# Two-layer graph network on one Trainium2 core: target rows of the last stage gathered per edge tile instead of scattered per node group

## The chip, the cores and the metric

The kernel runs on one core of a Trainium2 chip. The metric is the time of one execution on the device in microseconds; less is better. The tables of the kernel lie in the chip's HBM. The work is done by five engines that run beside each other and wait on semaphores: PE (matrix products and transposes), DVE (vector work), ACT (functions of one input, and copies out of the accumulator memory), POOL (a slower vector engine, which here issues the indirect transfers) and SP, which only issues transfers. Sixteen DMA engines carry out what SP, POOL and ACT issue; SP's and POOL's transfers stand in queues of their own (q1 and q0 in the profile).

## The reference

x has 50,000 rows (nodes) of 256 floats; there are 12,500 edges with a source and a target row each, sorted by target. Targets are drawn as 50000 u^2 with u uniform, so they are dense at low row numbers.

```
h  = relu(layernorm(x))
m  = relu(h[src] + edge_attr)
a  = h + segment_sum(m, dst)
y  = relu(batchnorm(a @ W1 + b1)) @ W2 + b2     # batchnorm over all nodes
g  = relu(graphnorm(layernorm_graph(y)))        # one graph: statistics over all nodes
x1 = x + h + g
h1 = relu(layernorm(x1))
out = x1 + relu(h1 @ W + segment_sum((h1 @ M)[src], dst))
```

## The kernel before

Node rows are worked on in 98 groups of 512 rows (four rows per partition; the last group has 336), edges in 99 tiles of 127 edges; a tile's partition 0 stands for what is carried over from the tile before. There are four stages with a barrier between them.

Stage 1 (from L299) reads x and the edges, sums each tile's messages by target and writes them to `sum_table`, and sums up the products of h from which the batchnorm's statistics are computed. POOL gathers source and target rows of x per tile (L440, L443) and scatters into `id_table`, for every node, the slot of its sum: tile times 128 plus partition, or a number out of bounds for a node without edges. At the end SP loads that table into `ids` in SBUF (L424), behind POOL's memset of its spare columns (L512, semaphore `ids_set`).

Stage 2 (L963 to L1313) computes y. Per group, SP loads x into one of four slots (L975), POOL clears a tile and gathers the sums into it (L1013 to L1020), ACT normalizes (L1052), POOL adds h to x (L1032), DVE adds sum and h, and PE multiplies. SP stores x + h and y into `xy_table` (L982, L989). The first eight groups stay in SBUF. SP also stores a tile of zeros, `blank`, into `x1d_table` once per step (L993); before the first of these it waits for POOL, which clears `blank` in its second step (L992, L1018). On DVE and ACT the batchnorm's factors bnA and bnC are made at the start of the stage; the square root for them (L1117) stands on ACT behind the normalization of the second group.

Stage 3 (L1374 to L1711) makes x1 and h1 @ W. Per group k and step: ACT applies the graph norm (L1501), PE transposes it back (L1671), DVE adds it to x + h (L1559, result `x1r`, eight buffers, semaphore `x1_done`), then statistics and normalization (L1532), transposes (L1685), the product with W (L1697), and DVE adds x1 (L1605, result `orr`, four buffers). SP's queue takes, in each step, the store of x1 of two groups before (L1424), the load of the group ten ahead (L1415; twelve slots, of which the first eight groups are there from stage 2) and the store of `orr` of eight groups before (L1434). All loops of this stage are written out. POOL issues four scatters per group (L1473): each of the four rows per partition goes to its slot in `x1d_table` if the node has one. DVE may write an `x1r` buffer again only when these scatters and the store of x1 have landed (L1555, L1556). After its last scatter POOL waits for all stores of x1 and gathers the source rows of the first eight edge tiles of stage 4 (L1484, "early").

Stage 4 (L1737 on) takes per edge tile the source rows, gathered by POOL from `x1_table` (L1794), and the target rows, loaded by SP from `x1d_table` as 128 rows in one piece (L1782), computes both sides, and scatters the final rows into `out` (L1802).

What orders the work around the change is the program order on SP and POOL, each of which stops at its next wait, and these semaphores:

```
sp.wait_ge(x1_done, k + 1)                         # L1423, then the store of x1
after(dve, x1_out[b], 16 * bused)                  # L1555, group k waits for the store of k - 8
after(dve, xd_out[b], 16 * T * bused)              # L1556, and for its scatters
pool.wait_ge(x1_done, k + 1)                       # L1470, then four scatters
pool.wait_ge(x1_out[s], 16 * (-(-(NG - s) // RU))) # L1481, then the early gathers
```

Of the kernel before, what the change touches and what calls it, by code (L numbers as in the profile page):

```python
# [7 lines left out]
I32 = mybir.dt.int32  # L8
# [4 lines left out]
P = 128  # L13
# [130 lines left out]
def gnn_kernel(nc, x, src, dst, edge_attr, W1, b1, bn_gamma, bn_beta, W2, b2, ln_w, ln_b,  # L144
# [13 lines left out]
    with ExitStack() as ctx:  # L158
# [45 lines left out]
        ids = sb("ids", [P, 4 * UW * T + RU * T], I32)  # L204
# [67 lines left out]
        ids_set = sem("ids_set")  # L272
# [18 lines left out]
        spot_parts = sem("spot_parts")  # L291
        split_loaded = sem("split_loaded")
# [6 lines left out]
        with ExitStack() as scope, nc.Block() as block:  # L299
# [57 lines left out]
            def _(sp):  # L357
# [65 lines left out]
                sp.wait_ge(ids_set, 1)  # L423
                sp.dma_start(ids[:, 0:COLS], id_table.rearrange("(p t) a -> p (t a)", t=COLS)).then_inc(ids_in, 16)  # L424
# [5 lines left out]
            def _(pool):  # L430
# [79 lines left out]
                for s in range(EU):  # L510
                    pool.wait_ge(id_out[s], 16 * (-(-(ET - s) // EU)))
                pool.memset(ids[:, COLS:], NO_ROW).then_inc(ids_set, 1)  # L512
# [83 lines left out]
            def _(dve):  # L596
# [177 lines left out]
                dve.tensor_copy(index[:, :, 1], dst_f[:])  # L774
# [36 lines left out]
                for k in range(2, GU):  # L811
                    group((k, k, 0, GU))
                dve.wait_ge(split_loaded, 32)
# [108 lines left out]
        blank_made = sem("blank_made")  # L922
        slots_clear = sem("slots_clear")
# [16 lines left out]
        with ExitStack() as scope, nc.Block() as block:  # L940
# [12 lines left out]
            blank = sb("blank", [P, CH], scope=scope)  # L953
# [10 lines left out]
            def _(sp):  # L964

                def step(at):
                    if inside(at, NG):
# [28 lines left out]
                sp.wait_ge(slots_clear, 16 * ET)  # L996
                for s in range(AU):
                    sp.wait_ge(y_out[s], 16 * (-(-(NG - s) // AU) - KEPT // AU))
                for s in range(NU):
                    sp.wait_ge(xh_out[s], 16 * (-(-(NG - s) // NU) - KEPT // NU))  # L1000

            @block.gpsimd
            def _(pool):

                def step(at):
                    if inside(at, NG):
# [10 lines left out]
                        if is_int(k) and k == 1:  # L1017
                            pool.memset(blank[:], 0.0).then_inc(blank_made, 1)  # L1018
# [325 lines left out]
        xd_out = [sem(f"xd_out{s}") for s in range(RU)]  # L1344
        slot_set = sem("slot_set")
# [28 lines left out]
        with ExitStack() as scope, nc.Block() as block:  # L1374
# [6 lines left out]
            slot = sb("slot", [P, UW // RU, RU * T], I32, scope=scope)  # L1381
# [17 lines left out]
            def _(sp):  # L1399
# [17 lines left out]
                def step(at):  # L1417
                    two = back(at, 2)
# [20 lines left out]
                for s in range(RU):  # L1439
                    sp.wait_ge(x1_out[s], 16 * (-(-(NG - s) // RU)))  # L1440
                    sp.wait_ge(xd_out[s], 16 * sum(group_shape(k)[1] for k in range(s, NG, RU)))
# [4 lines left out]
            def _(pool):  # L1446
                def set_slots(r, part):

                    first = r * UW + part * RU
                    if is_int(r) and first >= NG:  # L1450
                        return
                    for s in range(RU):
                        after(pool, xd_out[s], 16 * T * (3 * r - 2 + part))
                    pool.nop(nofuse=True)
                    pool.tensor_copy(slot[:, part, :], ids[:, bass.ds(first * T, RU * T)]
                                     ).then_inc(slot_set, 1)

                def step(at):
                    k, u, r, _ = at
                    if u in (3, 11):  # L1460
                        set_slots(r, u // RU + 1)
                    if u == 19:
                        set_slots(r + 1, 0)
                    if not inside(at, NG):
                        return
                    s, _ = ring(at, RU)
                    part = u // RU
                    p, n = group_shape(k)
                    pool.wait_ge(slot_set, 3 * r + 1 + part)
                    pool.wait_ge(x1_done, k + 1)  # L1470
# [7 lines left out]
                set_slots(0, 0)  # L1478
                rounds(pool, step, NG, UW, ALL, 0)
# [7 lines left out]
                pool.wait_ge(early_in, 16 * EARLY)  # L1487

# [484 lines left out]
```

## Time and profile before

| | us |
|---|---|
| median of 3 runs | 2460.32 (2456.42 to 2461.31) |
| the profiled execution | 2453.98 |
| its span, first to last instruction | 2452.3 |
| PE busy | 2358.1 (96%) |
| DVE busy | 2055.0 (84%) |
| ACT busy | 1713.9 (70%) |
| POOL busy | 1709.8 (70%) |
| moved by DMA | 531.73 MB |

By the first transfers of each, stage 2 begins at 439.6 us, stage 3 at about 1626 and stage 4 at 2184.9. The busy times are sums over stages with different limits, so they are to be read by stage. PE's figure holds matmuls that overlap, and an engine's idle time costs nothing unless another one waits for it.

### The profile page before, as it was taken

To read this page: it belongs to the slowest core of one execution; us is meant where nothing else is said; L and a number is where in the kernel's file an instruction comes from. 1 tells how busy PE (TensorE), PEld (TensorE's weight loads), DVE (VectorE), ACT (ScalarE), POOL (GpSimd) and SP (SyncE) were. 2 spreads that over 40 slices of the span, in tenths; PEclk is the share of its full clock that TensorE was granted. 3 is DMA by queue.
4 is the path that set the end of the run, shared out by engine and by line. 5 is a ranking of instruction groups with operands and counts; after the bars stand their busy time and mean duration, and the time that the engine had idled before them with its cause. 6 is when DMAs were issued, how large, how long until landed. Compare 5 with 4: busy or idle time off the path is not lost. (4 is left out here: it accounts for less than half of the span.)

```text
span 2452.3 us, 48776 instructions
## 1 busy us (share of the span) xinstructions
PE 2358.1 (96%) x12271; PEld 2006.8 (82%) x12271; DVE 2055.0 (84%) x5707; ACT 1713.9 (70%) x3449; POOL 1709.8 (70%) x1599
## 2 busy tenths in 40 slices
PE   7999997799999999999999999979999999989997
PEld 6888886588888888888888888858888888969976
DVE  8999997598888888888888888967777777759986
ACT  6999997466666666666666666648888888846654
POOL 5777776577766667667766766627777777747776
PEclk8999999899999999999999999989999999999999
DMA  8999995323444443444344443359999999745553
GB/s 258 283 276 276 279 280 165 121 59 127 157 158 153 156 147 147 164 146 155 145 149 153 155 151 145 146 197 402 410 412 412 413 414 413 273 159 163 172 168 116
DMA packets 242978, 531.73 MB, mean 217 GB/s; under 512 B 53856, under 2 KB 141177, under 8 KB 231442
## 3 DMA queue, kind: packets, MB, share of 16 engines
q1 hardware_dynamic: 182434, 459.36, 50.8%
q0 software_dynamic: 59808, 70.24, 10.2%
q8 instruction: 50, 0.82, 0.1%
q14 instruction: 94, 0.77, 0.1%
q10 hardware_dynamic: 592, 0.54, 0.1%
HBM read 340.23 MB, written 286.84 MB: 256 GB/s over the span
## 5 line engine op out<-in xcount | busy, mean ns | idle before, releaser
L1020 POOL DMA_INDIRECT ar<-sum_table,idx x392 | 461.6, 1178 | 177.6 <-issue 96.2
L1067 ACT ACTIVATE r<-pair,bnC,bnA 128x512 f32<-128x512 f32 x392 | 306.1, 781 | 376.4 <-PE pair L1268 374.1
L1473 POOL DMA_INDIRECT x1d_table<-x1r,slot x392 | 384.1, 980 | 139.4 <-issue 123.3
L1175 DVE CAST rH<-r 128x512 fp32r<-128x512 f32 x392 | 388.1, 990 | 93.4 <-ACT r L1067 93.2
L1697 PE MATMUL pair<-Ws,h1T 128*128 128x256 f32 x1568 | 359.0, 382 | 7.7 <-DVE orr L1605 6.5
L1697 PEld LDWEIGHTS pair<-Ws,h1T 128*128 128x128 f32 x1568 | 289.4, 189 | 52.5 <-issue 13.8
L1284 PE MATMUL bank<-rH,W2h 128*128 128x512 f32 (+1 forms) x784 | 305.2, 389 | 1.8 <-ACT yr L1081 1.8
L1284 PE MATMUL bank<-rL,W2h 128*128 128x512 f32 (+1 forms) x784 | 305.3, 389 | 0.0
L1284 PE MATMUL bank<-rH,W2l 128*128 128x512 f32 (+1 forms) x784 | 304.4, 388 | 0.0
L1184 DVE TENSOR_TENSOR rL<-r,rH 128x512 fp32r<-128x512 f32 x392 | 273.9, 699 | 13.5
L836 PE MATMUL bank<-hr 128*128 128x257 f32 (+1 forms) x1568 | 274.2, 329 | 9.5 <-ACT hr L535 9.4
L836 PEld LDWEIGHTS bank<-hr 128*128 128x128 f32 x1568 | 250.8, 192 | 36.9 <-ACT hr L535 10.1
L1268 PE MATMUL pair<-tH,W1h 128*128 128x512 f32 (+1 forms) x784 | 250.0, 400 | 0.0
L1268 PE MATMUL pair<-tH,W1l 128*128 128x512 f32 (+1 forms) x784 | 241.7, 390 | 0.0
L1268 PE MATMUL pair<-tL,W1h 128*128 128x512 f32 (+1 forms) x784 | 240.9, 388 | 0.0
L1605 DVE SCALAR_TENSOR_TENSOR orr<-pair,x1r 128x1024 f32<-128x1024 f32 x98 | 120.0, 1225 | 137.7 <-DMA out<-orr 75.9
L1032 POOL TENSOR_TENSOR xr<-xr,hr 128x1024 f32<-128x1024 f32 x90 | 220.0, 2445 | 7.1 <-ACT hr L1052 4.9
L1013 POOL MEMSET ar<- 128x1024 f32 x98 | 95.0, 970 | 172.4 <-PE pair L1252 157.0
L1532 ACT ACTIVATE h1r<-x1r,n,r 128x256 f32<-128x256 f32 x392 | 202.7, 594 | 0.0
L535 ACT ACTIVATE hr<-xr,nmr,rstd 128x256 f32<-128x256 f32 x392 | 202.4, 587 | 0.1
L1052 ACT ACTIVATE hr<-xr,nmr,rstd 128x256 f32<-128x256 f32 x360 | 195.6, 595 | 0.0
L1284 PEld LDWEIGHTS bank<-rH,W2h 128*128 128x128 f32 x784 | 147.2, 188 | 32.6 <-ACT yr L1081 2.5
(246 smaller groups left out, 5232.6 us busy)
## 6 DMA issues: line engine op xcount, KB each, us to landing
xr<-in_x SPq DMA_DIRECT2D x186, 512.0 KB, 3.8
xy_kept<-xy_table SPq DMA_DIRECT2D x57, 1024.0 KB, 20.6
x_table<-x1r SPq DMA_DIRECT2D x97, 512.0 KB, 19.8
out<-orr SPq DMA_DIRECT2D x97, 512.0 KB
xy_table<-xr SPq DMA_DIRECT2D x89, 512.0 KB, 2.6
xy_table<-yr SPq DMA_DIRECT2D x89, 512.0 KB, 3.2
xyr<-xy_table SPq DMA_DIRECT2D x32, 1024.0 KB
sum_table<-e_tot SPq DMA_DIRECT2D x99, 128.0 KB
```

The costliest lines, as they stand in the source:

```text
L535: last = act.activation(hr[0:p, h, j, 0:CH], xr[0:p, s, j, :], ACT.Relu, bias=nmr[0:p, bass.ds(k * T + j, 1)], scale=rstd[0:p, bass.ds(k * ...
L836: return pe.matmul(o, a, b, start=False, stop=False, skip_group_check=True)
L1020: pool.indirect_dma_start(ar[0:p, s, j, :], None, sum_table[:, :], bass.IndirectOffsetOnAxis(ap=idx[0:p, s, j:j + 1], axis=0), bounds_chec ...
L1032: pool.tensor_tensor(xbuf(k, s)[0:p, 0:n, :], xbuf(k, s)[0:p, 0:n, :], hr[0:p, h, 0:n, :], ALU.add).then_inc(xh2_done, 1)
L1067: act.activation(r32[:, m, 0:n], z_ps[m][:, 0:n], ACT.Relu, bias=bnC[:, m:m + 1], scale=bnA[:, m:m + 1]).then_inc(r_kept, 1)
L1175: dve.tensor_copy(rH[:, s, m, 0:n], r32[:, m, 0:n]).then_inc(rh_kept, 1)
L1184: dve.tensor_tensor(rL[:, s, m, 0:n], r32[:, m, 0:n], rH[:, s, m, 0:n].bitcast(FP32), ALU.subtract).then_inc(rl_kept, 1)
L1268: last = pe.matmul(z_ps[m][:, 0:n], w[:, c, m * P:(m + 1) * P], t[:, s, c, 0:n], start=i == 0, stop=i == len(parts) - 1)
L1284: last = pe.matmul(y_ps[c][:, 0:n], w[:, m, c * P:(c + 1) * P], t[:, s, m, 0:n], start=m == 0 and i == 0, stop=m == HC - 1 and i == 2)
L1473: pool.indirect_dma_start(x1d_table[:, :], bass.IndirectOffsetOnAxis(ap=slot[0:p, part, s * T + j:s * T + j + 1], axis=0), x1r[0:p, s, j, ...
L1532: last = act.activation(h1r[0:p, f, j, :], x1r[0:p, s, j, :], ACT.Relu, bias=n3[0:p, s, j:j + 1], scale=r3[0:p, s, j:j + 1])
L1697: last = pe.matmul(tile_of(pair[2], j)[0:p, :], h1T[:, s, c, j * p:j * p + p], Ws[:, c, :], start=c == 0, stop=c == KC - 1)
```

## The change

In stage 3 POOL no longer scatters rows of x1 by node group. It goes by edge tile: it reads from a small table, `groups_up`, how far x1 must be (the group of the tile's last target, plus nine; x1_done at that value implies that the store of that group has landed, by the wait at L1555), waits, gathers the 128 target rows of the tile from `x1_table` into one of four buffers, and two tiles later writes this buffer into `x1d_table`. For the last groups SP raises `x1_done` by eight more, in its step 103, once all stores of x1 have landed. The waits of DVE and SP for the scatters go. The zeros that SP wrote into `x1d_table` in stage 2, and POOL's `blank`, go. In their place SP stores x + h of every group into `x1_table` in stage 2, from where stage 3 overwrites it; a slot of x is free when both of its stores have landed. Stage 1 computes `groups_up` on DVE with five small instructions, limits the target index to the last row, and has no spare columns in `ids` to fill.

```diff
@@ stage 1 @@
-        ids = sb("ids", [P, 4 * UW * T + RU * T], I32)
+        ids = sb("ids", [P, COLS], I32)
+        groups_up = sb("groups_up", [1, ET], I32)
...
-                sp.wait_ge(ids_set, 1)
-                sp.dma_start(ids[:, 0:COLS], id_table.rearrange("(p t) a -> p (t a)", t=COLS)).then_inc(ids_in, 16)
+                for s in range(EU):
+                    sp.wait_ge(id_out[s], 16 * (-(-(ET - s) // EU)))
+                sp.dma_start(ids[:], id_table.rearrange("(p t) a -> p (t a)", t=COLS)).then_inc(ids_in, 16)
...
-                for s in range(EU):
-                    pool.wait_ge(id_out[s], 16 * (-(-(ET - s) // EU)))
-                pool.memset(ids[:, COLS:], NO_ROW).then_inc(ids_set, 1)
...
-                dve.tensor_copy(index[:, :, 1], dst_f[:])
+                dve.tensor_scalar(index[:, :, 1], dst_f[:], float(NODES - 1), None, ALU.min)
...
+                dve.memset(groups_up[:, ET - 1:ET], NG - 1)
+                dve.tensor_copy(groups_up[:, 0:ET - 1], prev_last[0:1, 1:ET]).then_inc(groups_listed, 1)
+                dve.wait_ge(groups_listed, 1)
+                dve.tensor_scalar(groups_up[:, 0:ET - 1], groups_up[:, 0:ET - 1], 9, None,
+                                  ALU.logical_shift_right).then_inc(groups_listed, 1)
+                dve.wait_ge(groups_listed, 2)
+                dve.tensor_scalar(groups_up[:], groups_up[:], float(RU + 1), float(RU + NG), ALU.add, ALU.min)
@@ stage 2, SP and POOL @@
-                            after(sp, xh_out[s], 16 * (used - KEPT // NU))
+                            after(sp, xh_out[s], 32 * (used - KEPT // NU))
...
-                    if inside(three, NG) and not stays(three[0]):
+                    if inside(three, NG):
...
+                        sp.dma_start(group_rows(x1_table, k), xbuf(k, s)[0:p, 0:n, :]).then_inc(
+                            rows_kept if stays(k) else xh_out[s], 16)
+                    if inside(three, NG) and not stays(three[0]):
...
-                    if inside(at, ET):
-                        if is_int(at[0]) and at[0] == 0:
-                            sp.wait_ge(blank_made, 1)
-                        sp.dma_start(x1d_table[bass.ds(at[0] * P, P), :], blank[:]).then_inc(slots_clear, 16)
...
-                        if is_int(k) and k == 1:
-                            pool.memset(blank[:], 0.0).then_inc(blank_made, 1)
@@ stage 3, SP @@
+                    if is_int(at[0]) and at[0] == NG + 5:
+                        for s in range(RU):
+                            sp.wait_ge(x1_out[s], 16 * (-(-(NG - s) // RU)))
+                        sp.nop(nofuse=True).then_inc(x1_done, RU)
@@ stage 3, POOL: set_slots and the scatters go @@
-                    for j in range(n):
-                        pool.indirect_dma_start(x1d_table[:, :],
-                                                bass.IndirectOffsetOnAxis(ap=slot[0:p, part, s * T + j:s * T + j + 1], axis=0),
-                                                x1r[0:p, s, j, :], None, bounds_check=ET * P - 1,
-                                                oob_is_err=False).then_inc(xd_out[s], 16)
...
+                def fetch(t):
+
+                    s = t % TU
+                    up = pool.value_load(groups_up[0:1, t:t + 1], min_val=RU + 1, max_val=RU + NG)
+                    pool.wait_ge(x1_done, up)
+                    after(pool, targets_out[s], 16 * (t // TU))
                     pool.nop(nofuse=True)
+                    pool.indirect_dma_start(target_rows[:, s, :], None, x1_table[:, :],
+                                            bass.IndirectOffsetOnAxis(ap=index[:, t, 1:2], axis=0),
+                                            bounds_check=NODES - 1, oob_is_err=False).then_inc(targets_in[s], 16)
+
+                def put(t):
+
+                    s = t % TU
+                    pool.wait_ge(targets_in[s], 16 * (t // TU + 1))
                     pool.nop(nofuse=True)
+                    pool.dma_start(x1d_table[t * P:(t + 1) * P, :], target_rows[:, s, :]).then_inc(targets_out[s], 16)
+
+                for t in range(ET + 2):
+                    if t < ET:
+                        fetch(t)
+                    if t >= 2:
+                        put(t - 2)
...
+                for s in range(TU):
+                    pool.wait_ge(targets_out[s], 16 * (-(-(ET - s) // TU)))
@@ stage 3, DVE @@
-                        after(dve, xd_out[b], 16 * T * bused)
```

## Rows read from the trace of the kernel before

**Rows 1.** The page's 40 slices of the span: DMA share in tenths, GB/s.
```profile
DMA  8999995323444443444344443359999999745553
GB/s 258 283 276 276 279 280 165 121 59 127 157 158 153 156 147 147 164 146 155 145 149 153 155 151 145 146 197 402 410 412 412 413 414 413 273 159 163 172 168 116
```

**Rows 2.** Windows: PE, PEld, DVE, ACT, POOL busy us (count), clock, DMA share, GB/s.
```profile
40.00:400.00 360.00, 357.32 (x1968) 311.25 (x1967) 354.36 (x1875) 354.08 (x895) 273.02 (x265) 1.00 0.89 271
...
1669.00:1757.00 88.00, 88.00 (x542) 80.14 (x541) 68.48 (x204) 78.40 (x153) 67.44 (x71) 1.00 1.02 404
1757.00:2092.00 335.00, 331.12 (x1984) 295.07 (x1983) 253.32 (x745) 287.18 (x559) 251.37 (x264) 1.00 1.03 412
...
500.00:1550.00 1050.00, 1049.32 (x4984) 875.14 (x4983) 918.80 (x1162) 647.34 (x1068) 735.78 (x625) 1.00 0.40 146
```

**Rows 3.** Line L1605 in three stretches of stage 3, and what ended its waits.
```profile
L1605 DVE SCALAR_TENSOR_TENSOR orr<-pair,x1r x18: 1223/1225/1225, 1662.4 to 1750.8; 128x1024 f32<-128x1024 f32 x18
...
L1605 DVE SCALAR_TENSOR_TENSOR orr<-pair,x1r x64: 1223/1225/1226, 1750.8 to 2091.5; 128x1024 f32<-128x1024 f32 x64
...
  DMA out<-orr: 73.5, 54
...
L1605 DVE SCALAR_TENSOR_TENSOR orr<-pair,x1r x13: 1224/1225/1225, 2102.0 to 2164.0; 128x1024 f32<-128x1024 f32 x13
```

**Rows 4.** DMA queues from 1669 to 2092 us: packets, MB, share of 16 engines.
```profile
q1 hardware_dynamic: 34005, 164.83, 95.3%
q0 software_dynamic: 15566, 8.22, 6.7%
```

**Rows 5.** DMA issues, whole span: count, KB each, median us from issue to landing.
```profile
x_table<-x1r SPq DMA_DIRECT2D x97, 512.0 KB, 19.8
...
W1s<-x_table,index POOLq DMA_INDIRECT x16, 4.1
```

**Rows 6.** The same queue view from 1640 to 1669 us.
```profile
q0 software_dynamic: 916, 1.49, 13.6%
```

**Rows 7.** The same queue view from 40 to 400 us, in stage 1.
```profile
q1 hardware_dynamic: 50859, 73.74, 64.4%
q0 software_dynamic: 11320, 23.17, 23.7%
```

**Rows 8.** The page's groups: busy us, mean ns, idle before.
```profile
L1473 POOL DMA_INDIRECT x1d_table<-x1r,slot x392 | 384.1, 980 | 139.4 <-issue 123.3
```

**Rows 9.** Line L460, POOL's one register load from SBUF: ns, start.
```profile
L460 POOLq TENSOR_LOAD <-unsorted x1: 502/502/502, 8.0 to 8.0; - x1
```

**Rows 10.** Timeline, end of stage 3: start us, us, what, idle before it.
```profile
2162.20 1.01 POOL L1484 DMA_INDIRECT W2s<-x_table,index  x1 [0.30 <-issue]
...
2164.03 1.23 DVE L1605 SCALAR_TENSOR_TENSOR orr<-pair,x1r 128x1024 f32<-128x1024 f32 x1 [3.61 <-PE pair L1697]
...
2179.30 1.22 DVE L1605 SCALAR_TENSOR_TENSOR orr<-pair,x1r 84x1024 f32<-84x1024 f32 x1 [3.84 <-PE pair L1697]
...
2184.89 0.34 SPq L1782 DMA_DIRECT2D f_d<-x1d_table  x1
```

**Rows 11.** Timeline, start of stage 2.
```profile
447.75 0.31 POOL L1018 MEMSET blank<- 128x256 f32 x1
...
448.48 0.42 SPq L975 DMA_DIRECT2D xy_kept<-in_x  x1
...
451.14 0.21 DVE L1229 TENSOR_TENSOR small<-vec,small 128x4 f32<-128x4 f32 x1
...
452.41 2.07 ACT L1052 ACTIVATE hr<-xy_kept,nmr,rstd 128x256 f32<-128x256 f32 x4 [7.08 <-DMA xy_kept<-in_x]
...
454.39 0.28 ACT L1117 ACTIVATE small<-small,eps 128x4 f32<-128x4 f32 x1
```

**Rows 12.** Timeline, DVE in stage 1, at the place of the new instructions.
```profile
15.79 0.26 DVE L806 SCALAR_TENSOR_TENSOR parts<-parts 128x99 int32<-128x99 int32 x1
```

**Rows 13.** GB/s in 40 slices of the stretch from 1669 to 1757 us.
```profile
GB/s 422 402 411 386 400 418 383 400 343 400 426 390 375 350 411 420 406 416 389 384 421 382 415 423 408 420 411 411 419 410 403 411 414 418 409 419 395 426 414 400
```

More of the change, by code:

```diff
@@ L271, in gnn_kernel @@
         sum_out = [sem(f"sum_out{s}") for s in range(EU)]
-        ids_set = sem("ids_set")
         ids_in = sem("ids_in")
@@ L291, in gnn_kernel @@
         spot_parts = sem("spot_parts")
+        groups_listed = sem("groups_listed")
         split_loaded = sem("split_loaded")
@@ L921, in gnn_kernel @@
         xh_out = [sem(f"xh_out{s}") for s in range(NU)]
-        blank_made = sem("blank_made")
-        slots_clear = sem("slots_clear")
+        rows_kept = sem("rows_kept")
         a2_clear = sem("a2_clear")
@@ L952, in gnn_kernel @@
             yr = sb("yr", [P, AU, KC, GC], scope=scope)
-            blank = sb("blank", [P, CH], scope=scope)
             idx = sb("idx2", [P, AU, T], I32, scope=scope)
@@ L989, in step @@
                         sp.dma_start(y_part(group_block(xy_table, k))[:, :, 0:n], yr[:, s, :, 0:n]).then_inc(y_out[s], 16)
-                    if inside(at, ET):
-                        if is_int(at[0]) and at[0] == 0:
-                            sp.wait_ge(blank_made, 1)
-                        sp.dma_start(x1d_table[bass.ds(at[0] * P, P), :], blank[:]).then_inc(slots_clear, 16)
                 rounds(sp, step, WHOLE - 2, NU, NPEEL, NG - WHOLE + 2 + 6)
-                sp.wait_ge(slots_clear, 16 * ET)
                 for s in range(AU):
@@ L999, in _ @@
                 for s in range(NU):
-                    sp.wait_ge(xh_out[s], 16 * (-(-(NG - s) // NU) - KEPT // NU))
+                    sp.wait_ge(xh_out[s], 32 * (-(-(NG - s) // NU) - KEPT // NU))
+                sp.wait_ge(rows_kept, 16 * KEPT)
             @block.gpsimd
@@ L1343, in gnn_kernel @@
         o_out = [sem(f"o_out{s}") for s in range(OL)]
-        xd_out = [sem(f"xd_out{s}") for s in range(RU)]
-        slot_set = sem("slot_set")
+        TU = 4
+        targets_in = [sem(f"targets_in{s}") for s in range(TU)]
+        targets_out = [sem(f"targets_out{s}") for s in range(TU)]
         g_done = sem("g_done")
@@ L1380, in gnn_kernel @@
             orr = sb("orr", [P, OL, T, CH], scope=scope)
-            slot = sb("slot", [P, UW // RU, RU * T], I32, scope=scope)
+            target_rows = sb("target_rows", [P, TU, CH], scope=scope)
             st6 = sb("st6_3", [P, RU, T, 6], scope=scope)
@@ L1438, in _ @@
                 rounds(sp, step, WHOLE - LEAD, UW, ALL, LEAD + NG - WHOLE + 9)
-                for s in range(RU):
-                    sp.wait_ge(x1_out[s], 16 * (-(-(NG - s) // RU)))
-                    sp.wait_ge(xd_out[s], 16 * sum(group_shape(k)[1] for k in range(s, NG, RU)))
                 for s in range(OL):
@@ L1446, in _ @@
             def _(pool):
[L1447 to L1453, printed above, removed]
-                    pool.nop(nofuse=True)
-                    pool.tensor_copy(slot[:, part, :], ids[:, bass.ds(first * T, RU * T)]
-                                     ).then_inc(slot_set, 1)
@@ L1458, in step @@
[L1458 to L1470, printed above, removed]
-                    pool.nop(nofuse=True)
-                    for j in range(n):
-                        pool.indirect_dma_start(x1d_table[:, :],
-                                                bass.IndirectOffsetOnAxis(ap=slot[0:p, part, s * T + j:s * T + j + 1], axis=0),
-                                                x1r[0:p, s, j, :], None, bounds_check=ET * P - 1,
-                                                oob_is_err=False).then_inc(xd_out[s], 16)
@@ L1478, in _ @@
-                set_slots(0, 0)
-                rounds(pool, step, NG, UW, ALL, 0)
+                def fetch(t):
[3 more added lines that the diff above has]
+                    after(pool, targets_out[s], 16 * (t // TU))
+                    pool.nop(nofuse=True)
+                    pool.indirect_dma_start(target_rows[:, s, :], None, x1_table[:, :],
+                                            bass.IndirectOffsetOnAxis(ap=index[:, t, 1:2], axis=0),
+                                            bounds_check=NODES - 1, oob_is_err=False).then_inc(targets_in[s], 16)
```

## The prediction

> **What bounds the kernel now.** I read the busy and DMA lines of the page by slices, then windows by stage, because one share over the span would mix four stages with different limits. DMA is nearly full in stage 1 (slices 0 to 6), at three to four tenths in stage 2, full at some 412 GB/s in stage 3 (slices 27 to 33), and half used in stage 4 [rows 1]. The windows say what stands against that: in stage 1 PE and DVE work 354 to 357 of 360 us, in stage 2 PE works 1049.32 of 1050 us, and in stage 3 PE is also busy, but the DMA share reads 1.02 to 1.03 [rows 2]. So in stage 3 two limits lie close together, and its pace tells which holds. One result per group leaves DVE at L1605. Eighteen of them from 1662.4 to 1750.8 are 5.20 us apart (88.4 / 17); the next 64, to 2091.5, are 5.41 us apart (340.7 / 63), and there DVE waits 73.5 us for out<-orr, a store that must free its buffer; once the loads are over, the pace is 5.17 us again (62.0 / 12) [rows 3]. 5.2 us is what PE needs; 5.41 us is what the DMA engines need. A group moves 2 MiB by plain DMA (1 MiB in, 0.5 MiB of x1 out, 0.5 MiB of results out). The SP queue's 164.83 MB took 95.3% of 423 us, 2.45 us per MB, so 2.10 MB cost 5.1 us; the scatters, on the POOL queue, took 6.7% on top [rows 4]. A store of x1 lands 19.8 us after its issue [rows 5]: the queue is full, not slow. I conclude that from 1640 to about 2092 stage 3 ends when its DMA work is done, and every microsecond of engine time added there is one of time.
>
> **Stage 3, DMA.** The change takes the row scatters away. Their queue, q0, was busy 13.6% of 29 us and 6.7% of 423 us, 3.9 + 28.3 = 32 us [rows 4, 6]. It adds, for each of 99 edge tiles, a gather of 128 rows of 1 KB and a write of as much, 0.131 MB each. From the drawn dst, 90 tiles become ready while DMA is still full (tile 89 needs 89 groups; the groups near node 0 hold ten tiles each, the last ones half a tile). Neither price is in the trace of before, so I bound both. Below: a tile moves at the big transfers' 2.45 us per MB, 0.32 us for each half. Above: q0 in stage 1, nearly all such gathers in a busy DMA, took 23.7% of 360 us for 23.17 MB, 3.68 us per MB or 0.48 us per tile; q1 there, many of its rows 1 KB or shorter, took 64.4% for 73.74 MB, 0.41 us [rows 7]. I take 0.40 for the gather, midway, since dst is sorted and half of the gathers of that row are of random src; and 0.36 for the write, midway too. 90 x 0.76 = 68 us, less 32: **+36 us**. Bounds: 90 x 0.64 - 32 = +26, and 90 x 0.95 - 32 = +53, the upper one with the write at 0.47, a little above its row since it is issued by POOL. Nothing hides this while DMA is full; were there room, it would cost nothing (a rival below). DVE also loses its wait for the scatters, but no such wait shows, so that is 0.
>
> The Trainium skill (HBM Reference, Access) says that a core streaming alone can reach about 425 GB/s, bounded by its 16 DMA engines. The trace holds 412 over the long stretch, so by it about 3% would be left (the second rival).
>
> **Stage 3, POOL.** It loses 392 scatters of 980 ns, 384 us [rows 8], and gets 99 gathers, 99 puts, and 99 register loads at 0.50 us [rows 9]. A gather to an idle queue takes 1.01 us and the next follows 0.30 us later; a put I bound by what SP needs for such an issue, 0.34 us, and by POOL's 1.01 [rows 10], and take as 1.0, the row of its own engine. That is about 3.1 us per tile, 310 us in a stage of 500: POOL falls behind where tiles are dense and catches up by the middle. Nobody waits for it there, since it no longer holds x1r.
>
> **The tail of stage 3.** Here POOL does come last. Five tiles (94 to 98) have targets in the last eight groups. Their x1_done value is given by SP only at its step 103, behind the out store of group 94, so behind that group's L1605, which ends at 2164.03 + 1.23 = 2165.3 [rows 10]. In program order then follow 5 gathers and 7 puts (92 and 93 are queued behind gather 94) at 1.31 us and four register loads at 0.5: 15.7 + 2.0 = 17.7 us, to 2183.0. Then the 8 early gathers, which now run at 2153 to 2163, quite covered: the last starts at 2183.0 + 7 x 1.31 = 2192.2 and lands 4.1 us later [rows 5], 2196.3. Stage 4's first DMA is now at 2184.9, 4.4 us after the last result left DVE (2179.30 + 1.22) [rows 10]; of these 4.4 I leave 1.5, an estimate, for the change of stage alone, so it comes at 2197.8: **+13 us**. With puts at 0.34 it is +8 (7 x 0.67 less); with one landing more exposed, +16. SP's new wait at step 103 holds up the out stores of groups 95 to 97, but the last x1 store is issued four steps before it, some 20 us: 0.
>
> **Stage 2.** Two things. First, its start. SP issues a zero row store before the second x load, and waits for POOL's blank, made at 447.75; so the second load goes out at 448.48, ACT stands 7.08 us for it until 452.41, and the square root for bnA (L1117), behind it on ACT, starts at 454.39 although its input was ready at 451.14 + 0.21 [rows 11]. Without blank ACT is free by then: 454.39 - 451.5, about **-2.5 us**, as all of PE's work follows from it. It is at least 0, and at most -3.0. Second, the steady state. SP loses 99 stores of 128 KB and gets 98 of up to 512 KB (x1_table is filled here once): 51 - 13 = 38 MB more, 93 us of DMA time at 2.45 us per MB, in a stage whose DMA share is 0.40 over 1050 us, with PE never idle [rows 2]. The x load of a slot now waits for two stores; with four slots and some 12 us per group (1186 us for 98 of them) I count it 0. If that cover were gone, 1.3 us (0.524 MB) in each of 86 groups would be the price, +110 us; PE's 1049 of 1050 speaks against it.
>
> **Stage 1.** Five tiny DVE instructions more, two of them behind semaphores. DVE is full, so they count: a neighbour of that kind takes 0.26 us [rows 12]; five of them, pipelined but for two waits, **+0.7 us**, at most 1.3. The clamp of the index takes the place of a copy; SP's new wait for id_out is for scatters that POOL had waited for anyway: 0. Stage 4 reads the same table with the same instructions: 0.
>
> **Sum.** +36 + 13 - 2.5 + 0.7 = **+47 us**. The profiled execution took 2453.98 us (span 2452.3), 6.3 under the median 2460.32 of the three runs; the sum gives 2501 against the one, 2507.5 against the other. I predict 2505. A measurement here tells 0.2%, 5 us, from no change.
>
> **Rivals.**
> *Stage 3 isn't bound by DMA work but by the SP queue's order* (7%): out stores stand 20 us in SP's own queue [rows 5], four buffers at 5.2 us; transfers of another queue slip in between, and without the scatters the pace falls back to PE's 5.20: 63 x 0.21 = -13, with -2.5 + 0.7 and a tail of 8 to 13: 2453 to 2458, faster or the same. It decides if the added 0.76 us per tile finds gaps. Against it: DMA shares of 1.02 for 420 us [rows 2].
> *DMA has a little room left* (12%): in 2.2 us slices of the early stage the rate touches 426 GB/s [rows 13], against 412 on average [rows 2]. If denser queues let the engines hold 426, 3.4% more, each MB costs 0.08 us less; for the some 190 MB of the full stretch that is -15, to about 2490. Against it: the rate stays at 412 for 335 us while the queue is never empty. (The Trainium skill, HBM Reference, as above, has this ceiling; the trace sides against it so far.)
> *Round trips hold POOL up* (3%): a put waits for its gather and stands two tiles back. If a gather took the 19.8 us of the x1 stores to land, a tile would take some 10 us, 99 of them 1050 us from 1669 on, and stage 4 would start over 500 us late: near 3000. It decides from 5 us per tile. The landing of 4.1 us on POOL's own queue [rows 5], taken when DMA was less full, says 3.1. The Trainium skill (DMA: Bandwidth & Descriptors, Queues, rings and completion order) has each engine take turns between queues packet by packet, which would keep POOL's transfers out of SP's backlog; no row of before shows that.
>
> **How the numbers follow.** Forecast 78%, rivals 7, 12 and 3. The bounds together give +32 (26 + 8 - 3 + 0.7) to +70 (53 + 16 + 0.7), 2486 to 2530 over both bases; the second rival reaches 2490. I take 2480 to 2528. Faster 4% and the same 5%: the first rival, and a part of low ends together; slower 91%.
>
> **What would show it.** DVE's L1605 some 5.7 us apart in the middle of stage 3 with longer waits for out<-orr, DMA share still 1.02 and GB/s about 410; q0 busy some 68 us instead of 32 before the loads end; POOL's early gathers behind the last out store, and stage 4's first load some 50 us later than now, about 13 of it after the last out store; ACT's 7.08 us wait at the start of stage 2 gone, with PE's full pace there unchanged. I am wrong if L1605's pace stays at 5.4 or less, if GB/s rises clearly over 413, if POOL waits for landings over most of the stage, or if PE shows gaps in stage 2.

## The result and the profile after

The changed kernel takes 2500.28 us (median of 8 runs, 2496.28 to 2503.27) beside 2456.38 us for the kernel before on the same chip (8 runs): a ratio of 1.0176, with an interval of 1.0165 to 1.0188. It is slower by 1.8%, inside the range and 5 us under the 2505 that was forecast. Its profiled execution took 2503.04 us, 49.1 more than the one of before. The spans divide so (starts of the first transfers of a stage and of line L1599, which was L1605 before):

| stretch | before | after | difference | forecast |
|---|---|---|---|---|
| stage 1, to the first load of stage 2 | 439.6 | 446.6 | +7.0 | +0.7 |
| from there to the 18th result of stage 3 | 1211.2 | 1213.8 | +2.6 | -2.5 |
| the next 64 results | 346.0 | 367.6 | +21.6 | +36 |
| the last 16 results | 82.5 | 82.5 | 0 | 0 |
| last result to stage 4's first load | 5.6 | 23.6 | +18.0 | +13 |
| stage 4 | 267.4 | 267.2 | -0.2 | 0 |

Every cost sits where it was expected but two, and none has the size that was given to it. That the sum came out right to 2 us in the profile is luck: a stage 3 cheaper by 14 us met 16 us more elsewhere.

**Stage 3.** Line L1599 of the kernel after, in the two stretches that answer to [rows 3]; after each, what ended its waits (us, times):

```profile
L1599 DVE SCALAR_TENSOR_TENSOR orr<-pair,x1r x18: 1223/1225/1226, 1671.9 to 1760.4; 128x1024 f32<-128x1024 f32 x18
its engine sat idle before it (us, times) until:
  PE pair L1691: 21.6, 18
...
L1599 DVE SCALAR_TENSOR_TENSOR orr<-pair,x1r x65: 1223/1224/1226, 1760.4 to 2128.0; 128x1024 f32<-128x1024 f32 x65
its engine sat idle before it (us, times) until:
  DMA out<-orr: 94.6, 53
```

For the first 18 results PE sets the pace (88.5 / 17 = 5.21 us; `pair` in the line is the name of PE's output tile). For the next 64 it is 367.6 / 64 = 5.74, and the wait for the store of `orr` has grown from the 73.5 us of [rows 3] (74.8 with one result more, as here) to 94.6 us, nearly as much as the stretch. The windows of the kernel after, as [rows 2], show DMA still full, at a rate somewhat above the 412 GB/s of before:

```profile
1680.00:1766.00 86.00, 86.00 (x529) 78.37 (x528) 67.00 (x201) 76.40 (x149) 30.98 (x38) 1.00 1.02 413
1766.00:2128.00 362.00, 340.10 (x2024) 300.88 (x2023) 256.89 (x757) 292.63 (x569) 110.13 (x137) 1.00 1.02 417
```

The DMA queues of the kernel after over the full stretch, 1649 to 2128 us (packets, MB, share of 16 engines), and its issues there (KB each, median us to landing):

```profile
q1 hardware_dynamic: 36054, 175.59, 89.5%
q0 software_dynamic: 8352, 22.82, 12.0%
...
x_table<-x1r SPq DMA_DIRECT2D x87, 512.0 KB, 20.9
...
x1d_table<-target_rows POOLq DMA_DIRECT2D x86, 128.0 KB, 7.1
target_rows<-x_table,index POOLq DMA_INDIRECT x88, 7.3
```

POOL's queue q0 takes 12.0% of 479 us, 57.5 us, for 88 gathers and 86 puts: 0.66 us for a gather with its put (a pair, from here on), where the forecast had 0.76 and its lower bound 0.64. POOL's transfers land in 7 us while the x1 stores on SP's queue take 20.9.

The two queues over the same 64 results, before (1750.8 to 2096.8 us) and after (1760.4 to 2128.0):

```profile
q1 hardware_dynamic: 28331, 136.29, 96.1%
q0 software_dynamic: 12695, 5.70, 6.0%
```

```profile
q1 hardware_dynamic: 27776, 134.31, 88.9%
q0 software_dynamic: 6815, 18.62, 12.7%
```

q0 grew from 20.8 us (6.0% of 346.0) to 46.7 (12.7% of 367.6). SP's queue alone takes 332.5 us before and 326.8 after, about the 333 us that PE needs for 64 results, so there is no room for what POOL's queue adds.

POOL's gathers from 1766 to 2050 us, with the idle time before them and what ended it:

```profile
L1457 POOL DMA_INDIRECT target_rows<-x_table,index x60 | 62.0, 1034 | 179.2 <-DMA x1d_table<-target_rows 142.0 <-DVE x1r L1553 27.0 <-issue 10.2
```

Half of these 284 us POOL waited for one of its own puts to land.

**The tail.** POOL's last work in stage 3 of the kernel after and the last result (timeline: start, us, what, idle before it), then the drain that ends POOL's stage (the views of lines L1376 after and L1374 before: ns, start), and SP's first load of stage 4:

```profile
2197.93 1.03 POOL L1457 DMA_INDIRECT target_rows<-x_table,index  x1 [18.38 <-SPq L1423]
...
2210.48 1.22 DVE L1599 SCALAR_TENSOR_TENSOR orr<-pair,x1r 84x1024 f32<-84x1024 f32 x1 [3.84 <-PE pair L1691]
...
2211.60 0.54 POOL L1466 DMA_DIRECT2D x1d_table<-target_rows  x1 [2.98 <-DMA target_rows<-x_table,index]
2212.69 1.08 POOL L1477 DMA_INDIRECT W1s<-x_table,index  x1 [0.55 <-issue]
...
2221.90 0.99 POOL L1477 DMA_INDIRECT W2s<-x_table,index  x1 [0.30 <-issue]
```

```profile
L1376 POOLq DRAIN  x1: 8232/8232/8232, 2224.9 to 2224.9; - x1
...
L1374 POOLq DRAIN  x1: 3964/3964/3964, 2165.1 to 2165.1; - x1
```

```profile
2234.13 0.81 SPq L1776 DMA_DIRECT2D f_d<-x1d_table  x2
```

POOL stands 18.38 us until SP's raise of `x1_done`; its next gather starts 1.5 us after the result of group 94 is made (2195.2 + 1.2 = 2196.4). From there the chain runs as forecast: five gathers and their puts to 2212.69 (16.3 us after 2196.4, forecast 17.7), early gathers to 2222.9, landed by 2224.9. What the forecast did not have is the drain of 8.23 us behind it. In the kernel before it was 3.96 us long at 2165.1, while results were still being made.

**The start of stage 2.** ACT at that place in the kernel after (timeline), and the granted clock of PE there (windows, columns as in [rows 2]):

```profile
451.46 4.04 ACT L1053 ACTIVATE hr<-xy_kept,nmr,rstd 128x256 f32<-128x256 f32 x8 [3.95 <-DMA xy_kept<-in_x]
462.30 0.30 ACT L1118 ACTIVATE small<-small,eps 128x4 f32<-128x4 f32 x1 [6.80 <-DVE small L1228]
```

```profile
449.00:452.60 3.60, 3.60 (x6) 1.49 (x5) 0.00 (x0) 1.14 (x3) 2.68 (x4) 0.53 1.02 401
...
456.00:473.10 17.10, 11.30 (x49) 10.38 (x48) 5.83 (x16) 2.47 (x5) 8.04 (x10) 0.50 0.10 30
```

The wait of 7.08 us for the second x load [rows 11] is gone: ACT has done both groups by 455.5 and then stands 6.80 us for DVE's input of the square root. That input comes while PE runs at the lower of its two levels, 1.2 GHz (0.50; 0.53 over a window that begins a little before the fall), in two stretches; in the 3.2 us before the first of them it had worked 0.78 us. That the clock makes it late is shown further down, by an execution of the same stage 2 at the full clock. The square root stands 15.7 us behind the stage's first load (462.30 - 446.6), where before it stood 14.8 behind (454.39 - 439.6).

### The profile page after: what moved, and what is told of

Same layout as the page of the kernel before. It is cut to its first block and busy times, and to the rows that moved or that the text cites. A ratio compares the mean times of both kernels' runs of the same rounds, so it can differ in the third digit from the quotient of the medians.

```text
span 2501.3 us, 48523 instructions
## 1 busy us (share of the span) xinstructions
PE 2375.6 (95%) x12271; PEld 2013.9 (81%) x12271; DVE 2062.5 (82%) x5711; ACT 1714.9 (69%) x3449; POOL 1489.2 (60%) x1390
## 5 line engine op out<-in xcount | busy, mean ns | idle before, releaser
L1457 POOL DMA_INDIRECT target_rows<-x_table,index x99 | 102.3, 1033 | 442.8 <-DVE x1r L1553 225.4
L1599 DVE SCALAR_TENSOR_TENSOR orr<-pair,x1r 128x1024 f32<-128x1024 f32 x98 | 120.0, 1224 | 159.6 <-DMA out<-orr 95.7
```

## The experiments

All of them are edits of the changed kernel unless another one is named; ratios are to the kernel before.

**The late release.** SP raises `x1_done` for the last five tiles three steps earlier:

```diff
-                    if is_int(at[0]) and at[0] == NG + 5:
+                    if is_int(at[0]) and at[0] == NG + 2:
```

> Only change against the changed kernel: SP raises x1_done for the last five tiles in its step 100 instead of 103. Theory (the tail hangs on POOL: last five tiles, eight early gathers, then POOL's DRAIN of 8.2 us, 23.6 us in all from the last L1599 to stage 4's first load): the release comes three steps of 5.1 us earlier, less some 3 us for the landing of the last x1 store, so stage 4 starts 12 to 15 us earlier after the last L1599, at 9 to 12 us instead of 23.6, and the time is about 2487. Rival (the stage's end is set by the last out store and the landing of what DMA still holds): the distance stays near 23 us and the time near 2500.

2486.25 us, ratio 1.0109 (1.0088 to 1.0129): 14 us come back. POOL's drain and SP's first load of stage 4 in this kernel:

```profile
L1376 POOLq DRAIN  x1: 8232/8232/8232, 2205.4 to 2205.4; - x1
```

```profile
2201.55 1.00 POOL L1477 DMA_INDIRECT W2s<-x_table,index  x1 [0.30 <-issue]
...
2214.70 0.81 SPq L1776 DMA_DIRECT2D f_d<-x1d_table  x2
```

The last result starts at 2205.85 here, so stage 4 follows 8.9 us later instead of 23.6. The drain is as long as in the changed kernel and starts when the last result does. The place of the release made 14.7 of the 18.0 us by which the tail had grown.

**The price of a put.** Each of the first 88 puts is made twice, the second time into a table that nobody reads:

```diff
+                    if t < 88:
+                        pool.dma_start(x1d_copy[t * P:(t + 1) * P, :], target_rows[:, s, :]).then_inc(targets_out[s], 16)
```

> Against the changed kernel: each of the first 88 puts is issued a second time, into a table that nobody reads. Theory (stage 3 ends when its DMA work is done; a put costs 32 packets of 159 ns on 16 engines, 0.32 us): 88 x 0.32 = +28 us in stage 3, time about 2528, pace of L1599 in the middle about 6.0 us instead of 5.74. Rival one (tile traffic slips into gaps, the loss comes from POOL's round trips or waits): under +8 us. Rival two (a put of 1 KB rows costs 0.36 to 0.47 us as forecast): +32 to +41.

2527.35 us, ratio 1.0279 (1.0256 to 1.0301), 27 us above the changed kernel, although stage 2 begins 5.4 us earlier in its profile (at 441.2 us). Line L1602, its L1599, in the middle of stage 3, with what ended its waits, and the queues in the same stretch:

```profile
L1602 DVE SCALAR_TENSOR_TENSOR orr<-pair,x1r x65: 1223/1224/1226, 1754.7 to 2151.2; 128x1024 f32<-128x1024 f32 x65
...
  DMA out<-orr: 131.1, 60
```

```profile
q1 hardware_dynamic: 28235, 136.24, 83.8%
q0 software_dynamic: 10368, 28.33, 18.0%
```

The 64 results take 396.5 us, 29 more, and the wait for the store is 36 us longer. 71 of the second puts fall into this stretch: q0 takes 71.4 us of it instead of 46.7, 24.7 more, and SP's queue moves 1.9 MB more than in the changed kernel, 4.7 us at 2.43 us per MB. Together these are the 29 us: DMA work in this stretch is paid in full.

**The five small instructions.** They stand behind stage 2's work on DVE instead of in stage 1:

```diff
-                dve.memset(groups_up[:, ET - 1:ET], NG - 1)
...
+                dve.memset(groups_up[:, ET - 1:ET], NG - 1)
```

> Against the changed kernel: the five small DVE instructions that make groups_up move from the start of stage 1 to the end of DVE's work in stage 2. Theory (stage 1 runs 7 us longer in the profile since these instructions shift DVE against POOL, so that DVE's two TENSOR_SCALAR per tile meet POOL's issue of a gather and take 0.47 and 0.41 us instead of 0.28): stage 1 is 5 to 8 us shorter, its TENSOR_SCALAR back at 0.28 us, time about 2494. Rival one (the longer TENSOR_SCALAR come and go from run to run, whatever the code): no change in the median, within 2 us. Rival two (the buffers' places in SBUF, which this does not change, cause it): stage 1 stays 7 us longer.

2495.80 us, ratio 1.0143 (1.0123 to 1.0162): 4.5 us less than the changed kernel, six times what the forecast gave these instructions. It was run again, with the changed kernel itself beside it on the same chip, with the five instructions put alone into the kernel before, and together with the early release:

> The changed kernel unaltered, beside the next three on the same chip. If the length of stage 1 comes and goes from run to run with the same program, its profile may show either form (TENSOR_SCALAR of e_sel at 0.28 or at 0.45 to 0.47 us; second stage from 440 or from 446 us) and its times spread by 7 us. If it belongs to the program, the long form shows again: second stage from 446 us. Time 2500, stage 4's first load 23.6 us after the last L1599.

> The changed kernel with groups_up made at the end of stage 2, as before, now in five rounds beside the unaltered one. Theory (the five DVE instructions at the start of stage 1 put DVE and POOL into the slow relation for the whole stage): 4 to 8 us under the unaltered one in the median, short form of stage 1 in the profile. Rival (chance from run to run): within 2 us of the unaltered one.

> The kernel before, with the five DVE instructions that make groups_up (nobody reads it) and its buffer put into stage 1, and nothing else. Theory (these instructions make stage 1 long): stage 1 longer by 5 to 8 us, time 2461 to 2465. Forecast on record: +0.7 us for the instructions themselves. Rival (chance, or other parts of the change such as the index clamp and POOL's shorter end): within 2 us of before in the median.

> Both cheaper forms together: release at SP's step 100 and groups_up at the end of stage 2. If the two add up: 14 us from the tail and some 4 from stage 1, about 2482; what is left over before, 24 us, is then the DMA work of stage 3 (+22) and a tail 3 us longer than before.

The changed kernel again took 2500.27 us (1.0172), with the move 2494.21 (1.0155, 1.0141 to 1.0169); the kernel before with the five instructions 2462.90 beside 2458.57 (1.0019, 1.0010 to 1.0028); both edits together 2482.30 (1.0095, 1.0080 to 1.0111). So the instructions cost 4 to 6 us in stage 1, in the kernel before as in the changed one. The groups of DVE and POOL from 100 to 380 us show how. Before:

```profile
L684 DVE TENSOR_SCALAR e_sel<-e_bc,carry_key 128x128 f32<-128x128 int32 x69 | 19.3, 279 | 0.0
```

```profile
L440 POOL DMA_INDIRECT e_s<-in_x,index x70 | 72.7, 1038 | 21.4 <-issue 21.4
```

After:

```profile
L683 DVE TENSOR_SCALAR e_sel<-e_bc,carry_key 128x128 f32<-128x128 int32 x69 | 32.4, 469 | 0.0
```

```profile
L442 POOL DMA_INDIRECT e_s<-in_x,index x68 | 79.7, 1172 | 20.7 <-issue 20.7
```

The kernel before with the five instructions, and the changed kernel with them moved:

```profile
L686 DVE TENSOR_SCALAR e_sel<-e_bc,carry_key 128x128 f32<-128x128 int32 x69 | 32.1, 465 | 0.0
...
L451 POOL DMA_INDIRECT id_table<-index,spot x69 | 78.4, 1137 | 21.0 <-issue 21.0
```

```profile
L682 DVE TENSOR_SCALAR e_sel<-e_bc,carry_key 128x128 f32<-128x128 int32 x70 | 19.6, 280 | 0.0
```

An instruction that nobody changed takes 469 ns instead of 279, once per tile, over the whole stage, and one of POOL's transfers grows too: the gather of source rows in the changed kernel (1172 for 1038), the scatter into `id_table` in the kernel before with the five instructions (1137 for 1056; there the gather stays at 1037). The five instructions themselves are over by 24 us of the span. With them in stage 1 five of six profiles have the long form (451 to 469 ns), without them none of eight; the exception is the kernel with the doubled puts (280 ns). So they tip it rather than fix it, and what decides is open. The Trainium skill (SBUF — State Buffer, SBUF: two separate sides) has DVE and GpSimd share one port pair, which certain forms of DVE's instructions and GpSimd's hold in turn for a whole instruction; that a transfer of POOL's grows beside DVE's instruction agrees with it, but no run shows the port.

Both kernels with the early release also show what the start of stage 2 is worth with PE's clock full for longer. ACT there, with the move and without it:

```profile
455.62 0.30 ACT L1111 ACTIVATE small<-small,eps 128x4 f32<-128x4 f32 x1 [2.64 <-DVE small L1221]
...
457.38 0.30 ACT L1118 ACTIVATE small<-small,eps 128x4 f32<-128x4 f32 x1 [2.78 <-DVE small L1228]
```

The square root stands 11.6 us behind the first load of stage 2 in both (444.0 and 445.8), 3.2 less than before; PE was granted 1.00 over the first 10 us of the stage. It isn't the edits that do this: up to stage 3 the early release alone is the changed kernel's own program, whose square root stood 15.7 us behind. What PE's clock does here differs from one execution to the next. From the first load of stage 2 to the first of stage 3 the twelve profiles of changed kernels in this document took 1183.9 to 1186.1 us in six, where the square root came 11.5 to 13.3 us behind the first load, and 1187.6 to 1189.4 in the other six, where it came 15.3 to 16.5 behind; the changed kernel with the five instructions moved, one program profiled twice, shows both (1188.5 and 1184.5). The kernel before took 1186.7, and 1187.9 with the five instructions.

**The fill of x1_table.** Stage 2 stores x + h a second time, into a table that nobody reads, another 51 MB:

```diff
+                        sp.dma_start(group_rows(x1_copy, k), xbuf(k, s)[0:p, 0:n, :]).then_inc(
+                            rows_kept if stays(k) else xh_out[s], 16)
```

> Against the changed kernel: in stage 2 the store of x + h that fills x1_table is issued a second time per group, into a table that nobody reads (another 51 MB). Theory (stage 2 is PE's, DMA at half use, so the fill is free): no change, 2500 within 3 us, PE without gaps in stage 2. Rival (the fill costs something by contention or by later loads, part of the 44 us): what one fill costs is paid again, 5 us or more, seen as gaps of PE in stage 2.

2501.65 us, ratio 1.0163 (1.0141 to 1.0185), the changed kernel's own time. The window of stage 2 in this kernel:

```profile
500.00:1550.00 1050.00, 1049.47 (x4985) 875.45 (x4984) 918.71 (x1162) 646.98 (x1069) 740.26 (x625) 1.00 0.60 224
```

DMA share rises to 0.60, from 0.40 before and 0.48 in the changed kernel, and PE works 1049.47 of 1050 us all the same. A kernel without the fill wasn't tried.

**Less DMA work in stage 3.** If stage 3 pays for DMA work, taking pairs out must bring its pace back to PE's. Beginning with the kernel of both edits, the target rows of some tiles are neither gathered nor put in stage 3; POOL gathers them in stage 4, where SP loaded them. In all four the loops of SP and DVE in stage 4 are also written out; the set of tiles is the only difference between them:

```diff
+        def direct(t):
+
+            return t >= 94 or t >= 12 and t % 12 in (1, 2, 4, 5, 7, 8, 10, 11)
...
                 for t in range(ET + LATE):
                     if EARLY <= t < ET:
                         gather(t)
+                        if direct(t):
+                            gather_targets(t)
```

> Of the 99 tiles only the first 12 are still gathered and put in stage 3; the target rows of the other 87 are gathered by POOL in stage 4, straight into f_d, in place of SP's load. With the five small instructions moved to stage 2 and the early release. Theory (stage 3 is paid by DMA work): without some 76 pairs the queue has room, L1605's pace falls to PE's 5.20 us over the 64 results where after had 367.6 us and before 346.0: about 333 to 336 us, and the tail goes back to about 5.6 us. Stage 4 pays: POOL has 2.04 us of issues per tile there and gets 1.03 more, 3.07 against a period of 2.70 us: 87 x 0.37 = 32 us longer if POOL has no other slack. Sum on the kernel before: -2 (blank) - 11 + 32 = 2477 against 2458. Rival (the pace of stage 3 is set by SP's order, not by DMA work): the 64 results stay at 346 us or more, 2490.

> Two of three tiles from the 12th on, and the last five, gathered in stage 4 (59), 40 tiles put in stage 3. Theory: 28 pairs after the 17th result cost 0.65 us each, 18 us of DMA work less than the 32 us of the scatters and the same as the room: 64 results in about 336 to 340 us; tail 6 us; stage 4 has 2.04 + 0.6 x 1.03 = 2.66 us of POOL per tile against 2.70: longer by 0 to 8 us. Sum: 2458 - 2 - 8 + 4 = 2452. Rival (POOL's gathers wait for each other, so stage 4 grows with each of them): +0.37 us for each of 59, 22 us, 2470.

> Every second tile from the 12th on, and the last five, gathered in stage 4 (46), 53 tiles put in stage 3. Theory: about 42 pairs in the full stretch at 0.65 us, 27 us of DMA work against the 32 of the scatters: 64 results in 340 to 346 us, tail 6 us, stage 4 2.04 + 0.46 x 1.03 = 2.51 us of POOL per tile, under its period of 2.70: 0. Sum: 2458 - 2 - 4 = 2452. Rival as above: 46 x 0.37 = 17 us, 2468.

> Every third tile from the 12th on, and the last five, gathered in stage 4 (32), 67 tiles put in stage 3. Theory: some 55 pairs in the full stretch at 0.65 us, 36 us of DMA work against 32: 64 results in 347 to 352 us, tail 6 us, stage 4 as before. Sum: 2458 - 2 + 4 = 2460. Rival as above: 32 x 0.37 = 12 us, 2470.

| kernel | gathered in stage 4 | put in stage 3 | 64 results | to stage 4's first load | stage 4 | median | ratio |
|---|---|---|---|---|---|---|---|
| before | 0 | 0 (scatters) | 346.0 | 5.6 | 267.4 | 2457.66 | |
| after | 0 | 99 | 367.6 | 23.6 | 267.2 | 2500.28 | 1.0176 |
| both edits | 0 | 99 | 368.9 | 9.7 | 267.3 | 2482.30 | 1.0095 (1.0080 to 1.0111) |
| every third | 32 | 67 | 351.1 | 5.5 | 312.0 | 2507.58 | 1.0201 (1.0187 to 1.0215) |
| every second | 46 | 53 | 342.8 | 5.5 | 329.7 | 2513.80 | 1.0233 (1.0219 to 1.0247) |
| two of three | 59 | 40 | 334.0 | 5.4 | 349.5 | 2524.25 | 1.0275 (1.0261 to 1.0289) |
| all from 12 on | 87 | 12 | 333.0 | 5.4 | 384.2 | 2558.54 | 1.0414 (1.0400 to 1.0428) |

Stage 3 did as the theory said in all four, with two of three tiles a little better: expected were 347 to 352, 340 to 346, 336 to 340 and 333 to 336 us. With no transfer of POOL's left, line L1607 (its L1599, with all tiles from 12 on moved) waits for PE alone. Below it are SP's queue and its stores of x1 in the same stretch:

```profile
L1607 DVE SCALAR_TENSOR_TENSOR orr<-pair,x1r x65: 1224/1225/1226, 1749.9 to 2082.9; 128x1024 f32<-128x1024 f32 x65
...
  PE pair L1699: 72.6, 65
...
q1 hardware_dynamic: 28450, 136.12, 101.0%
...
x_table<-x1r SPq DMA_DIRECT2D x64, 512.0 KB, 7.6
```

DMA's share reads 1.01 here too, although nothing waits for a store. So a share of 1.0 doesn't tell which of two limits sets the pace; the time to landing (7.6 us instead of 20.9) and what ended DVE's waits do.

Stage 4 was mis-sized in every expectation, the rival's too: it grew by 44.6, 62.3, 82.1 and 116.8 us, 1.34 to 1.39 per tile gathered there. Between the first and the last, which differ in the set of tiles alone, it is 72.2 us for 55 tiles, 1.31 each, so it isn't the written-out loops. POOL's timeline there, before and with two of three tiles, shows why:

```profile
2299.29 1.03 POOL L1794 DMA_INDIRECT f_s<-x_table,index  x1 [0.30 <-DVE f_o L1911]
2300.63 1.01 POOL L1802 DMA_INDIRECT out<-f_o,index  x1 [0.31 <-issue]
2301.95 1.04 POOL L1794 DMA_INDIRECT f_s<-x_table,index  x1 [0.31 <-issue]
```

```profile
2302.01 1.03 POOL L1800 DMA_INDIRECT f_s<-x_table,index  x1 [0.30 <-DVE f_o L1928]
2303.35 1.01 POOL L1816 DMA_INDIRECT f_d<-x_table,index  x1 [0.31 <-issue]
2304.66 1.03 POOL L1808 DMA_INDIRECT out<-f_o,index  x1 [0.30 <-issue]
2305.99 1.03 POOL L1800 DMA_INDIRECT f_s<-x_table,index  x1 [0.30 <-issue]
```

Already before, POOL issues one transfer every 1.33 us with nothing between them but the 0.30 us marked "issue"; two per tile are 2.66 of the stage's 2.70 us per tile. The expectations had read these 0.30 us as slack. They belong to the price of an issue. POOL paces stage 4 in these four kernels, and it had no room before: the first 32 gathers cost as much each as the later ones. (PE was near its limit there as well, at 185.91 us busy of the 190 from 2240 to 2430.) No version here beats the kernel before; the best of the changed ones is the one with both edits, 24 us behind it.

## Why the prediction was right, point by point

**What bounds stage 3: right.** The pace follows DMA work both ways: 29 us more for the doubled puts, and PE's 333 us (5.20 each) once POOL's transfers are gone. The first rival, that SP's order sets the pace and other transfers slip into gaps, is excluded by both. The prediction's own argument against it, "DMA shares of 1.02 for 420 us", would not have done so: the share is 1.01 where PE sets the pace.

**Stage 3, DMA, +36: the mechanism right, the size off.** The step that failed is the price "0.40 for the gather, midway" and "0.36 for the write, midway too". The rows of stage 1 gave too dear a comparison: a pair took 0.66 us, hardly more than the lower bound's 0.64. The single packets in the traces agree. POOL's of 4,096 bytes took 160.5 ns on average over the 64 results after and SP's of that size 159.7; from 40 to 400 us of the kernel before they had taken 231.6 and 196.7. So packets of that size were dear in stage 1 on both queues, and a row transfer costs no more per byte than a big store; why stage 1's are dear is open. Over the 64 results q0 grew by 26 us, SP's queue had 2.0 MB less to move there, 5 us at its 2.43 us per MB, and that leaves 21 for the 21.6 that were measured. The second rival, room left in DMA, took next to nothing: SP's price per MB went from 2.44 to 2.43 us. The rate rose from 412 to 417 GB/s, over the 413 that the prediction had set as a sign of being wrong, because the scatters went, whose 5.70 MB had cost 3.6 us per MB. (The ceiling of about 425 GB/s stands in the Trainium skill, HBM Reference, under Specifications (TRN2), not under Access; the mean rates of 410 to 421 GB/s over this stretch stay below it.) The sign "5.7 us apart" came true (5.74), but 36 us over 64 results would have been 5.97: the text named a sign that did not fit its own sum.

**POOL in stage 3: too low, at no cost.** Forecast were 3.1 us per tile; from 1680 to 1766 us POOL did 20 gathers, 4.3 us each, and from 1766 to 2050 us 60, 4.7 each, with half of that time spent on landings. That is close under the 5 us per tile from which the third rival decides, and half way to the sign "POOL waits for landings over most of the stage". Transfers land in 7.3 us, not the 4.1 of [rows 5]. It cost nothing since nobody waits for POOL and it had caught up by the end, where it stood 18.38 us for x1. That POOL's transfers overtake SP's backlog (7.3 against 20.9 us) agrees with the turns between queues that the Trainium skill (DMA: Bandwidth & Descriptors, Queues, rings and completion order) states.

**The tail, +13: right in place and order, short by 5.** The chain of five gathers and puts took 16.3 us for a forecast 17.7, with the puts at 0.58 us instead of 1.0 and a wait of 2.98 us for the last landing instead. The failed step is "of these 4.4 I leave 1.5, an estimate, for the change of stage alone": between the last landing and stage 4 stand 9.2 us (2224.9 to 2234.1), 8.23 of them POOL's drain. In the kernel before it was hidden behind the last results, and no row ahead of the prediction showed it.

**The start of stage 2, -2.5: measured +2.6 with the run-up of the stage.** The wait went as described. The step that failed is "It is at least 0, and at most -3.0": it leaves PE's clock out. In the changed kernel's profile PE was granted 0.50 where the square root's input is made, which took back more than ACT had gained. Where the clock stayed full for the first 10 us, as it had in the profile of before, the square root came 3.2 us earlier than before, and in three of these four profiles stage 2 was 2.2 to 2.4 us shorter, in the fourth 0.7. So the term was right for one course of the clock, and the changed program shows both courses.

**Stage 1, +0.7: measured +7.0 in the profile, 4 to 6 in medians.** The step that failed is the count itself: five instructions by their own duration. Their price was paid by a line that the change does not touch, by a way that stays open.

**Stage 2's fill and stage 4, 0 each: right.** Twice the fill changes nothing, and stage 4 took 267.2 us for 267.4.

With both edits the changed kernel stands 24 us behind in the medians. Its profile lies 30.6 us behind the profile of before (the one execution was slower than its median, the other faster): 22.9 in the 64 results of stage 3, 4.1 in the tail and 4.4 up to stage 2, less 0.8 elsewhere. The first part is in the idea itself: a target row that went once from SBUF into `x1d_table` is now read back and then written, in the one stage where DMA is full.

## What to carry to other kernels

Before work is moved between engines, look at which resource bounds the stage it lands in: POOL was freed of 220 us of work in the whole kernel and nobody was waiting for POOL in stage 3, while DMA, which was full, got 26 us more in the 64 results alone. A DMA share of 1.0 doesn't yet say that DMA sets the pace: look at what ended the waits and at how long transfers take to land. Price an issue on an engine by its start-to-start time, not by its busy time; what is marked "issue" between two transfers is no room for a third. And when an engine becomes the last one in a stage, add what ends its stage to the chain: here a drain of 8 us, which had been there before with 4 us, behind others.

## What was unexpected in the hardware

POOL's drain at the end of stage 3 was 1.45 to 8.23 us long in these runs (8.23 in the changed kernel and with the early release, 3.96 before). In the changed kernel and in the one before, no packet of POOL's queue moved during it; what sets its length is open. An instruction of DVE took 279 or 469 ns over a whole stage, and five instructions long past tip it in most profiles. Stage 2 took from 1184.5 to 1189.4 us in three executions of one and the same program up to there, with the course of PE's granted clock at its start. And gathers and puts of 1 KB rows cost DMA hardly more per byte than stores of 512 KB: 46.7 us for 18.62 MB is 2.51 us per MB, against 2.43 for SP's queue in the same stretch. Their data moved in packets of 4,096 bytes, the size of four rows, at the price of SP's packets of that size.
